# Value products ahead of the shifted scores in every even attention step

**Trace summary.** How to read it: one execution, slowest core, us unless ns; L and a number is a source line. 1 busy time by engine, 2 the same in 40 slices (tenths; PEclk the granted TensorE clock), 3 DMA queues, 4 the chain that set the end, 5 groups by cost and what they waited for, 6 DMA issues and landing times.

```text
span 364.9 us, 6834 instructions
## 1 busy us (share of the span) xinstructions
PE 344.4 (94%) x2236; PEld 262.2 (72%) x2236; DVE 255.0 (70%) x896; ACT 202.4 (55%) x323; POOL 181.1 (50%) x266
## 2 busy tenths in 40 slices
PE   8998889999999979979999999999999999999992
PEld 5785556767776647756766688888888888878881
DVE  5847977888699786977556587786455455457876
ACT  5897858959587764875545534654345444321230
POOL 5478656947767574974547312390444433021011
PEclk9999999999999999999999999999999999999998
DMA  7959988493756759769002200232222001001111
GB/s 253 386 113 204 201 127 150 92 208 69 141 75 112 166 92 240 90 132 281 10 7 85 98 1 0 59 99 75 86 86 61 26 29 31 0 0 60 57 57 57
DMA packets 79983, 37.56 MB, mean 103 GB/s; under 512 B 68688, under 2 KB 73168, under 8 KB 79952
## 3 DMA queue, kind: packets, MB, share of 16 engines
q1 hardware_dynamic: 77072, 35.08, 42.0%
q10 hardware_dynamic: 2880, 2.10, 2.7%
HBM read 17.24 MB, written 2.10 MB: 53 GB/s over the span
## 4 chain that ended last, share of the span: by engine, by line
PE 76%; DVE 7%; POOL 6%; ACT 4%; issue 4%; DMA 2%; ACTq 1%; POOLq 0%; DVEq 0%
PE bank L976 8%; PE bank L977 7%; PE bank L978 7%; PE st_pair L977 5%; PE st_pair L978 5%; PE st_pair L976 5%; PE s_pair L976 5%; PE s_pair L978 5%; PE s_pair L977 5%; PE bank L1103 5%; DVE SM L765 3%; PE st_pair L1086 3%; PE bank L1214 3%; PE bank L1215 3%; DMA QT<-MT 2%
## 5 line engine op out<-in xcount | busy, mean ns | idle before, releaser
L765 DVE CUSTOM_DVE_ANT_0 SM<-s_pair,K 128x128 bf16<-128x128 f32 (+1 forms) x172 | 52.3, 351 | 21.1 <-PE s_pair L1071 20.6
L556 ACT ACTIVATE PTS<-st_pair 128x768 f32<-128x768 f32 x64 | 51.8, 809 | 26.1 <-PE st_pair L1087 25.2
L355 POOL TENSOR_TENSOR GL<-gu_raw,GH 128x256 fp32r<-128x256 f32 x44 | 32.3, 764 | 49.6 <-ACT GH L596 49.5
L402 POOL TENSOR_SCALAR_AFFINE_SELECT PTS<-PTS 128x512 f32<-128x512 f32 x64 | 41.0, 647 | 9.2 <-ACT PTS L556 9.1
L687 ACT ACTIVATE f_a<-f_c 128x512 f32<-128x512 f32 x22 | 13.9, 633 | 53.7 <-DVE f_c L901 53.7
L765 DVE CUSTOM_DVE_ANT_0 SM<-bank,K 128x128 bf16<-128x128 f32 x84 | 26.4, 351 | 10.7 <-PE bank L1071 10.6
L1086 PE MATMUL st_pair<-QT 113*128 113x256 bf16 x128 | 28.3, 274 | 4.5 <-ACT PTS L556 4.4
L384 POOL TENSOR_TENSOR RQ<-RQ,QS 128x256 f32<-128x256 f32 x32 | 22.9, 716 | 19.2 <-ACT QS L530 18.6
L363 POOL TENSOR_TENSOR DL<-wd_raw,DH 128x256 fp32r<-128x256 f32 (+1 forms) x22 | 19.1, 890 | 24.5 <-ACT DH L600 24.5
L976 PE MATMUL st_pair<-YH,GH 128*128 128x512 f32 x80 | 31.2, 390 | 0.0
L977 PE MATMUL st_pair<-YL,GH 128*128 128x512 f32 x80 | 31.1, 389 | 0.0
(11 more groups left out here) (154 smaller groups left out, 942.4 us busy)
## 6 DMA issues: line engine op xcount, KB each, us to landing
gu_raw<-wgu SPq DMA_DIRECT2D x11, 512.0 KB, 3.8
w_raw<-wqkvo SPq DMA_DIRECT2D x6, 512.0 KB, 8.9
wd_raw<-wd SPq DMA_DIRECT2D x11, 256.0 KB, 2.9
RES<-x SPq DMA_DIRECT2D x4, 512.0 KB, 5.6
out<-o SPq DMA_DIRECT2D x7, 256.0 KB, 2.0
XR<-xT SPq DMA_DIRECT2D x3, 512.0 KB, 5.1
w_raw<-wqkvo ACTq DMA_DIRECT2D x4, 256.0 KB, 4.6
QT<-QS SPq DMA_TRANSPOSE x64, 3.3
```

Of the source, the lines that this page charges most:

```text
L355: last = nc.gpsimd.tensor_tensor(GL[:, slot, cols], gu_raw[:, raw, cols], GH[:, slot, cols].bitcast(F32), ALU.subtract)
L402: nc.gpsimd.affine_select(own, own, [[0, 4], [1, P]], ALU.is_ge, zero, base=0, channel_multiplier=-1).then_inc(S["cut"], 1)
L556: nc.scalar.activation(PTS[:, r:r + 2, 0:SW], st_pair[:, :, 0:SW], ACT.Sigmoid, scale=-1.0).then_inc(S["pr"], 1)
L765: last = nc.vector.tensor_tensor_reduce(out=SM[:, (2 * p + half) % 3, cols], in0=bS[(2 * p + half) % 3][:, cols], in1=above, scale=1.0, sc ...
```

**Old kernel.**

- time, median of 3 (lowest, highest): 368.16 us (366.96, 368.69)
- the profiled execution's own time, its span: 366.66 us, 364.9 us
- TensorE busy: 344.4 us (94%)
- VectorE, ScalarE, GpSimd busy: 255.0, 202.4, 181.1 us
- granted TensorE clock, mean: 0.995 of full speed
- 64 exponentials (L556): 809 ns each
- 64 masks (L402): 647 ns each
- TensorE idle ahead of the shifted scores (L1086), the whole span: 4.5 us
- TensorE idle ahead of the value products (L1103), the whole span: 2.2 us

**Reference program.**

```python
xq, xk = rotary_pos_emb(xq), rotary_pos_emb(xk)
scores = jnp.einsum('bqhd,bkhd->bhqk', xq, xk) * scale
scores = jnp.where(causal[None, None], scores, NEG_INF)
probs = jax.nn.softmax(scores.astype(jnp.float32), axis=-1)
out = jnp.einsum('bhqk,bkhd->bqhd', probs, xv).reshape(B, T, C)
x = _layernorm(x + out @ wo.T)
gate, up = einsum(x / 128, w_gate), einsum(x / 128, w_up)
inter_q = trunc(clip(silu(gate) * up * 128, -128, 127))
x = _layernorm(x + trunc(clip(einsum(inter_q, w_down) * 128, -128, 127)))
```

**Modification.** In each even step from 10 on to 70, `pv` is called before `shifted` instead of after it. Step 72 has no shifted scores left; steps that are odd are as before, and so are the lists of the other engines.

```diff
                 if LAG_M <= g <= NP + 1 and (g - LAG_M) % 4 == 0:
                     maxima((g - LAG_M) // 4)
+                if g >= LAG_PV and g % 2 == 0:
+                    pv((g - LAG_PV) // 2)
                 if LAG_ST <= g < NP + LAG_ST:
                     shifted(g - LAG_ST)
-                if g >= LAG_PV and g % 2 == 0:
-                    pv((g - LAG_PV) // 2)
                 for item in DENSE:
                     k, n = g - item[4], item[5]
```

**Estimate beforehand.** The prediction took the attention stage to be bound by TensorE; +1.0 (step 44), +1.0 (step 54), +0.3 (tail) and -0.6 (others) gave +1.7 us on 368.16, so 369.8 us, range 367.0 to 373.0.

**After the run.** The kernel now needs 1.8% more time.

| | before | after |
|---|---|---|
| median of 4 executions each (before: the three above and one more) | 367.56 us | 374.58 us |
| lowest to highest | 366.94 to 368.69 | 372.29 to 376.69 |
| profiled execution: its time, its span | 366.66, 364.9 us | 372.29, 370.6 us |
| TensorE busy in that span | 344.4 us | 342.7 us |

The ratio is 1.0183, 95% interval 1.0137 to 1.0228: about 7 us slower. The four executions of after are 372.29 and 372.52 us, with a mean granted TensorE clock of 0.997 and 0.993, and 376.65 and 376.69 us, with 0.976 and 0.981. The profiled one is of the first pair, and its clock is full until the last 2 us.

What follows compares the result with a forecast made beforehand.

Steps and rivals of the forecast that it cites:

- The main cause: Attention stage, even steps: value products moved ahead of the shifted scores wait for GpSimd's masks and so delay those scores.
- the term for the steps outside 44, 54 and the last ones: Other steps: dense products hide both orders; small new waits below 0.5 us, some savings; entered as -0.6 us.
- 0.2 us at step 56 and some tenths: Savings forecast at step 56 (0.2 us) and at the maxima (some tenths), against small new waits below 0.5 us.
- The wait of 1.51 us ahead of the shifted scores at 47.67 us: Shifted scores at 47.67 us: the 1.51 us wait comes before the first value product and stays.
- nearly all: TensorE, 45 to 255 us: the two swapped instructions account for nearly all idling, 4.4 us ahead of scores, 2.1 of value products.
- The term for step 54: Step 54: value products wait for GpSimd, shifted scores start some 3.3 us later, the next ones wait longer; +1.0 us.
- The term for step 44: Step 44: value products wait for GpSimd, shifted scores start some 1.9 us later, the next ones wait longer; +1.0 us.
- The last steps: Tail: 0.52 us won at step 68, but the last value product gets its mask up to 0.86 us later; +0.3 net.
- the saving forecast at step 68: Step 68, in the tail: value products fill the shifted scores' wait, winning 0.52 us.
- The rival of 365.5 us: 31 steps: early masks in most, cheaper switching (0.05 us a step), two 0.52 us waits won; faster by over 0.5%: 0.12.

**Why the prediction was right in direction and wrong in size.**

The prediction said 369.8 us, slower through the waits of the value products; measured were 374.58 us, 1.8% above the kernel before, outside the range of 367 to 373. In the sum +1.7 us stood as +1.0 for step 44, +1.0 for step 54, +0.3 for the last steps and -0.6 for all others. In the traces, both at full clock there, the change cost 4.9 us: -0.4, +3.2, +0.6 and +1.6, rounded. A step's stretch is taken from the first product behind its value products and shifted scores, in both orders.

- **The main cause was named, and is shown.** The value products stand in TensorE's list ahead of work that is ready, and wait for masks from GpSimd: 12.5 us idle ahead of them after, 2.2 before. (1.9 of the 12.5 us are a wait in step 10 for which the profile names no releaser.) With the value products made independent of the mask, the new order took 370.33 us and the old one 369.77, 0.6 us apart instead of 7.0. With the new order only in 19 steps in which the changed kernel's trace has no such wait, the kernel took 367.05 us against 368.39: by difference, the other 12 steps carry the whole loss. They were not run alone.
- **The step that failed is the term for the steps outside 44, 54 and the last ones.** The prediction put new waits there below 0.5 us, because dense products would hide both orders, and then entered -0.6 us in the sum, more saving than its own "0.2 us at step 56 and some tenths" gives. Measured were +1.6 us. Dense products did not hide a chain that runs over two steps: shifted scores, exponential, mask, value product. The swap takes 1.21 us out of the time that this chain has (in step 20, 4.38 us are left of 5.59), and where the mask was ready only 0.4 us early it makes a wait of 0.58 us. From step 12 to step 40 this cost 1.26 us (after 70.41 us, before 69.15).
- **A row was misread in the same term.** The wait of 1.51 us ahead of the shifted scores at 47.67 us was said to come before the first value product and to stay. It stands in step 10, whose value products follow at 48.11 us and now come ahead of it; they wait 1.93 us instead, and step 10 costs 0.3 us more. Also, the waits of the two instructions that change places were 6.5 of the 8.8 us that TensorE idled from 45 to 255 us, which is less than "nearly all".
- **The term for step 54 was mis-sized, for it ended at the next steps.** Forecast 1.0 us; steps 52 to 62 took 33.44 us instead of 30.28, 3.2 us more. The prediction had the delay of the shifted scores about right (3.3 us; 3.6 beyond the delay that was there at step 52 already) and followed it to their own exponential and mask. But these scores also release transposes, behind which a weight load is queued; it started at 171.67 us instead of 165.37, and the weight split of 2.8 us on GpSimd and the masks behind it came late, with a wait of 1.78 us in step 60. With the new order in step 54 alone the kernel took 369.96 us against 367.78; with it everywhere but there, 370.69, 3.9 us less than the changed kernel.
- **The term for step 44 had the wrong sign.** Forecast +1.0 us; steps 40 to 46 took 14.94 us instead of 15.37. The wait of the value products did grow, from 0.51 to 1.72 us, but waits of 0.52 and 0.37 us in the same step went and one of 1.16 us behind it fell to 0.63. All waits of the stretch come to 2.8 us in both traces; the 0.4 us are TensorE's busy time, 12.07 us instead of 12.53.
- **The last steps were mis-sized a little.** Forecast +0.3 us; steps 62 to 72 took 21.29 us instead of 20.70, +0.6. The last wait grew from 0.38 to 1.30 us, as argued. Of the saving forecast at step 68, 0.52 us, little was kept: the value product of that step now waited 0.52 us for its mask.
- **Half clock was not in the sum at all.** Two of four executions of the changed kernel had mean clocks of 0.976 and 0.981 and took 4.3 us more than those with 0.997 and 0.993 (376.7 against 372.4). The median of 374.58 us lies between the two pairs: the lower pair, 372.4 us, is 4.8 us above the kernel before, and the other 2.2 us come in by the upper pair. That half clock costs such times is seen in two other traces. With the new order in step 54 alone, the clock fell to its lower level, 1.2 GHz, 1.4 us after a wait of 2.03 us, for about 7 us, at a cost of about 2.1 us; with the new order everywhere but in step 54, it fell right after a wait of 1.93 us in step 10, for 3.5 us, and cost 1.5 us. The Trainium skill (TensorE: Matmul & The Clock Gate, Part 1, What's actually happening) says that the array's clock is halved or given in full by how busy the array has lately been; these traces agree on the two levels and on the order of events, and they don't show the rule itself.
- **What stays open** is where the clock fell in the two slower executions, as the profiled one ran at full clock, and how much of their 4.3 us it cost. Useless products put into the long waits gave 371.88 to 374.07 us with mean clocks of 0.989 to 0.996: less spread, but four executions each and overlapping intervals don't settle it. The mean clock alone doesn't give the time either: with the new order in step 54 alone, one execution took 369.22 us at 0.985 and another 371.36 at 0.988. Nor does half clock need the new order: with it in 19 steps only, one execution was at half clock for 3.6 us before the first changed step.
- **The rival of 365.5 us**, by which the new order would win if masks came early enough and the products themselves got cheaper, had a true core. TensorE's busy time fell from 344.4 to 342.7 us. The condition on the masks held in 20 of 31 steps.

**What to carry to other kernels.**

When two blocks in an in-order list change places, measure the time from producer to consumer for the whole chain, over all engines and steps, and hold it against how early each release came; the block that moves up loses its own length on the one side and the other block's on the other. Follow what the delayed block releases down to the DMA queue, since a load behind it can bring the delay back several steps later. And where some steps have slack and others don't, choose the order by step: here that turned 1.8% of loss into 0.3% of gain.

**What was not expected of the hardware.**

- The new order is slightly cheaper on TensorE where nothing waits: from the value product of step 22 to that of step 24 it is 5.16 us before, 5.10 after, and from 30 to 32 5.20 and 5.15. In the old order the value products start 0.15 us after the last shifted score starts, and dense products 0.79 us after the first value product; in the new one dense products start 0.03 us after the last shifted score. Some 0.05 us in each of 19 steps, an estimate of 1 us in all, is near the gain of 1.3 us (368.39 - 367.05; by the interval 0.2 to 1.7 us) of the kernel with the new order in 19 steps.
- With the new order in step 54 alone, a single wait of 2.03 us, with idle and light steps around it (TensorE 4.53 us busy of 7 from 156 to 163 us), came ahead of a stretch of 7 us at half clock; in the changed kernel's profiled execution a wait of 2.02 us at the same place did not. The wait of 1.93 us in step 10 did so with the new order everywhere but in step 54, and not in the changed kernel's. So the price shows in some executions and not in others, and a median over a few executions moves by it.
